# A graph transformer kernel: the first layer's down product in rounded passes throughout, buffers regrouped, and one GpSimd sum moved

**Profile.** The page is one execution under the profiler, slowest core; times in us unless marked ns, Lnnn a source line. Parts: engine busy times, 40 slices in busy tenths (PEclk is TensorE's granted clock), DMA queues, the critical chain, the costliest instruction groups (busy, mean ns, idle before and its releaser), DMA issues. The chain is left out here.

```text
span 2880.8 us, 117560 instructions
## 1 busy us (share of the span) xinstructions
PE 2645.6 (92%) x44480; PEld 2411.5 (84%) x44480; DVE 2012.6 (70%) x6103; ACT 1924.5 (67%) x5044; POOL 1620.0 (56%) x2677
## 2 busy tenths in 40 slices
PE   7999999978888888869999999999999999999956
PEld 5777777767777777759999999999999999999955
DVE  6887788844444444447777777877777888888868
ACT  4666666644444444437888888788787778888734
POOL 6777777610000000016888885666666677777755
PEclk9999999999999999989999999999999999999989
DMA  3111111000000000020000011100000100000003
GB/s 92 38 39 38 39 37 37 22 8 13 13 13 13 13 13 13 13 78 25 25 26 25 25 36 45 32 9 9 9 9 8 34 26 9 9 9 9 8 8 109
DMA packets 110837, 74.60 MB, mean 26 GB/s; under 512 B 51504, under 2 KB 109360, under 8 KB 110512
## 3 DMA queue, kind: packets, MB, share of 16 engines
q1 hardware_dynamic: 96800, 61.03, 7.3%
q10 hardware_dynamic: 13968, 12.72, 1.5%
HBM read 51.68 MB, written 22.02 MB: 26 GB/s over the span
## 5 line engine op out<-in xcount | busy, mean ns | idle before, releaser
L1637 PE MATMUL g_H<-g_hT_upper,g_w_upper 128*128 128x256 f32 x1536 | 461.4, 300 | 0.2
L1637 PE MATMUL g_H<-g_hT_upper,g_w_rest 128*128 128x256 f32 x1536 | 434.9, 283 | 0.0
L1637 PE MATMUL g_H<-g_hT_rest,g_w_upper 128*128 128x256 f32 x1536 | 434.6, 283 | 0.0
L1665 PE MATMUL g_F<-g_w_upper,g_act_upper 128*128 128x256 f32 x1408 | 410.3, 291 | 8.2 <-DVE g_act_rest L1405 4.9
L1190 ACT ACTIVATE g_act_raw<-g_H,g_small 128x256 f32<-128x256 f32 x768 | 319.5, 471 | 124.6 <-PE g_H L1637 123.5
L762 POOL COPY l_xt<-seq 128x64 f32 x256 | 60.5, 236 | 599.6 <-PE l_O L773 595.9
L1665 PE MATMUL g_F<-g_w_upper,g_act_rest 128*128 128x256 f32 x1408 | 395.8, 281 | 0.0
L1665 PE MATMUL g_F<-g_w_rest,g_act_upper 128*128 128x256 f32 x1408 | 395.1, 281 | 0.0
L330 ACT ACTIVATE a_probs<-a_S,a_nmax 128x256 f32<-128x256 f32 x512 | 236.7, 480 | 120.8 <-DVE a_nmax L424 87.9
L1405 DVE TENSOR_TENSOR g_act_rest<-g_act_raw,g_act_upper 128x512 fp32r<-128x512 f32 x352 | 267.9, 762 | 46.1 <-ACT g_act_upper L1195 40.5
L801 ACT ACTIVATE l_ic<-l_G 128x128 f32<-128x128 f32 x256 | 71.1, 278 | 342.4 <-PE l_G L773 342.4
(11 more groups left out here) (224 smaller groups left out, 8305.2 us busy)
## 6 DMA issues: line engine op xcount, KB each, us to landing
gmask<-masks ACTq DMA_DIRECT2D x97, 128.0 KB, 2.0
x<-in_x_dram SPq DMA_DIRECT2D x32, 256.0 KB, 3.1
a_adj<-in_adj_dram SPq DMA_DIRECT2D x32, 256.0 KB, 2.7
hidden<-l_hs SPq DMA_DIRECT2D x512, 16.0 KB, 1.4
seq<-hidden SPq DMA_DIRECT2D x32, 256.0 KB, 2.7
out_dram<-q_res SPq DMA_DIRECT2D x32, 256.0 KB, 2.1
masks<-gmask SPq DMA_DIRECT2D x32, 128.0 KB, 1.7
g_w_raw<-in_L_gnn_W_dram SPq DMA_DIRECT2D x6, 512.0 KB, 3.9
```

The lines of the kernel that those rows point to most:

```text
L1637: last = pe.matmul(hidden_bank[m // 2][:, m % 2 * N:(m % 2 + 1) * N], w[:, c, m * P:(m + 1) * P], x[:, c, :], start=(c == 0 and k == 0), s ...
L1665: last = pe.matmul(ff_bank[:, it * D:(it + 1) * D], x[:, m, it * P:(it + 1) * P], w[:, m, :], start=(m == 0 and it == 0 and k == 0), stop= ...
```

**Starting point.**

| What | Value |
|---|---|
| Time, median of three | 2882.18 us |
| Profiled execution: time, span | 2882.74 us, 2880.8 us |
| Mean granted TensorE clock | 0.984 |
| Busy: TensorE, VectorE, ScalarE, GpSimd | 2645.6, 2012.6, 1924.5, 1620.0 us |
| Layer 0, 1500 to 1600 us: TensorE, VectorE, ScalarE, GpSimd | 99.24, 78.57, 86.32, 82.71 us of 100 |
| Layer 1, 2000 to 2100 us: the same | 100.00, 76.63, 79.82, 66.06 us of 100 |
| Layer 2, 2500 to 2600 us: the same | 100.00, 86.23, 82.19, 78.09 us of 100 |

**Task.**

```python
def _L1_gnn_ref(node_features, adjacency_matrix, attn_w, attn_b, W1, b1, W2, b2, g1, beta1, g2, beta2):
    mask = adjacency_matrix.astype(jnp.float32) + jnp.eye(n, dtype=jnp.float32) > 0
    x = node_features
    for l in range(3):
        si = x @ attn_w[l, :d]
        sj = x @ attn_w[l, d:]
        scores = si[:, :, None] + sj[:, None, :] + attn_b[l]
        scores = jnp.where(scores >= 0, scores, 0.2 * scores)
        attn = jax.nn.softmax(jnp.where(mask, scores, -jnp.inf), axis=-1)
        agg = jnp.einsum('bij,bjd->bid', attn, x)
        h = layernorm(x + agg, g1[l], beta1[l])
        ff = jax.nn.gelu(h @ W1[l] + b1[l], approximate=False) @ W2[l] + b2[l]
        x = layernorm(h + ff, g2[l], beta2[l])
    return x
```

**Change tried.** In layer 0 the first bank is split like the others, and its down product becomes three rounded passes, run after up chunk 7 with the rest of the down chunks. `aw_first` gets its own buffer. To make room, the second product buffer (whose content nobody reads; only the accumulated sums are used) is laid on `probsT`, with waits added ahead of the write of `probsT`. At the start of the phase, VectorE makes the first half of the W1 split and the first aggregation's residual before the scores of graph 1's nodes. In the last layer GpSimd's `leave` sum comes ahead of the second root.

```diff
-        product = [sb(f"product{s}", [P, NT, D]) for s in range(2)]
+        product, aw_first = (sb("product", [P, NT, D]), probsT), sb("aw_first", [P, NT, D])
         act_rest, act_upper = sb("act_rest", [P, MC, N], F32R), sb("act_upper", [P, MC, N], F32R)
         act_raw = over("act_raw", [P, MC, N], act_at)
-        aw_first = over("aw_first", [P, NT, D], act_at + 4 * MC * N)
...
-        FIRST = (1, 0, 0)
         def banks(l):
-            return NB - FIRST[l]
+            return NB
-        def w2_part(l, half):
-            return slice(max(half * MC // 2, 2 * FIRST[l]), (half + 1) * MC // 2)
+        def w2_part(half):
+            return slice(half * MC // 2, (half + 1) * MC // 2)
...
 (gpsimd, body)
                     residual(*now)
+                    if gone is not None:
+                        leave(gone)
                     if behind:
                         rsqrt2(*behind)
                     if e is not None:
                         enter(e)
-                    if gone is not None:
-                        leave(gone)
                     residual_end(*now)
...
 (vector, turned)
                     dve.wait_ge(turned_ps, n + 1)
                     after(dve, agg_ps, n)
+                    if l == 0:
+                        dve.wait_ge(extra_done, min(b + 2, B) if isinstance(b, int) and b > 0 else 1 if isinstance(b, int) else b + 2)
+                    if l < L - 1 or isinstance(b, int) and b < 4:
+                        after(dve, pair_done, 2 * (n - 3))
                     dve.tensor_copy(probsT[:, :, :], turn_bank[:, :]).then_inc(turned_done, 1)
...
 (vector, start)
                     turned(*at)
+                    split_w1(0, 0)
+                    aggregated(*at)
                     pair_entered(1, 0)
                     pair_entered(1, 1)
                     as_neighbour(*soon)
-                    split_w1(0, 0)
-                    aggregated(*at)
...
 (vector, body)
-                    if FIRST[l] == 0:
-                        split_act(l, b, range(0, 1))
+                    split_act(l, b, range(0, 1))
                     if soon:
                         largest(*soon)
...
 (tensor, down)
-                        if q >= FIRST[l]:
-                            if m % 2 == 0:
-                                pe.wait_ge(act_done, before(l, banks) + b * banks(l) + q - FIRST[l] + 1)
-                            if first and q in (FIRST[l], NB // 2):
-                                pe.wait_ge(w2_done, 2 * l + q // (NB // 2) + 1)
-                            products = ((act_upper, w2_upper), (act_rest, w2_upper), (act_upper, w2_rest))
-                        else:
-                            if m % 2 == 0:
-                                pe.wait_ge(gelu_done, n * NB + q + 1)
-                            if first and m == 0:
-                                pe.wait_ge(w2_half_in, 16)
-                            products = ((act_raw, w2_raw),)
+                        if m % 2 == 0:
+                            pe.wait_ge(act_done, n * NB + m // 2 + 1)
+                        if first and m % (MC // 2) == 0:
+                            pe.wait_ge(w2_done, 2 * l + m // (MC // 2) + 1)
+                        products = ((act_upper, w2_upper), (act_rest, w2_upper), (act_upper, w2_rest))
...
 (tensor, body)
-                    early = 2 * FIRST[now[0]]
                     up(*now, range(2, 4))
                     if ahead:
                         aggregate(*ahead)
-                    if early:
-                        down(*now, range(0, early))
                     up(*now, range(4, MC))
-                    turning = 4 if early and ahead and ahead[0] == now[0] else 6
-                    down(*now, range(early, turning))
+                    turning = 4 if now[0] == 0 and ahead[0] == 0 else 6
+                    down(*now, range(0, turning))
                     if ahead:
                         turn_h(*ahead)
                     down(*now, range(turning, MC))
```

More of the change, by code:

```diff
@@ L1234, in w2_uppers @@
                     act.wait_ge((w2_half_in, net_in)[half], (l + 1) * 16)
-                    part = w2_part(l, half)
+                    part = w2_part(half)
                     act.activation(w2_upper[:, part, :], w2_raw[:, part, :], ACT.Copy).then_inc(w2_upper_done, 1)
@@ L1403, in split_act @@
                             dve.tensor_copy(act_upper[:, span, :], act_raw[:, span, :]).then_inc(upper_by_dve, 1)
-                            dve.wait_ge(upper_by_dve, before(l, dve_uppers) + b * dve_uppers(l) + q - FIRST[l] - on_act + 1)
+                            dve.wait_ge(upper_by_dve, before(l, dve_uppers) + b * dve_uppers(l) + q - on_act + 1)
                         dve.tensor_tensor(act_rest[:, span, :], act_raw[:, span, :], act_upper[:, span, :].bitcast(F32),
@@ L1649, in down @@
                         first = isinstance(b, int) and b == 0
-                        q = m // 2
-                        if q >= FIRST[l]:
-                            if m % 2 == 0:
-                                pe.wait_ge(act_done, before(l, banks) + b * banks(l) + q - FIRST[l] + 1)
-                            if first and q in (FIRST[l], NB // 2):
-                                pe.wait_ge(w2_done, 2 * l + q // (NB // 2) + 1)
-                            products = ((act_upper, w2_upper), (act_rest, w2_upper), (act_upper, w2_rest))
-                        else:
-                            if m % 2 == 0:
-                                pe.wait_ge(gelu_done, n * NB + q + 1)
-                            if first and m == 0:
-                                pe.wait_ge(w2_half_in, 16)
-                            products = ((act_raw, w2_raw),)
+                        if m % 2 == 0:
[3 more added lines that the diff above has]
+                        products = ((act_upper, w2_upper), (act_rest, w2_upper), (act_upper, w2_rest))
                         for it in range(NT):
```

**Effect.** Slower: a run takes 0.62% more time than it did.

The change makes the kernel slower: 2900.86 us (median of 4, 2896.93 to 2901.55) against 2881.99 us (the three runs of before and one more), a ratio of 1.0062 with a 95% interval from 1.0045 to 1.0080. The prediction was 2880.5 us with a range of 2868 to 2887 us.

A forecast was written before the change was run, and what follows sets the result against it. A chain from VectorE's residual to the last down chunks was taken to bound layer 0, absorbing TensorE's saving: -3 to +4 us over 32 graphs, opening about 1 us either way, last layer 0; 2880.5 us, range 2868 to 2887 us.

The forecast's parts named there:

- a chain from the residual through GpSimd's root to the last subtraction and the last down chunks: Layer 0, each graph: runs via ScalarE's first norm, fourth GELU and rounded copy; ends last, its length hardly changing.
- cheaper passes of TensorE: Layer 0: twelve rounded products (1.43 us) replace eight full-precision passes (1.72 us); 0.29 us a graph, mostly turned into waiting.
- The new waits and the shared buffer: Waits added for the buffers: own instructions finished long before, so a cost under 0.1 us.
- the length of the chain: Layer 0, residual to last down chunks: hardly changes; per graph about 0, over 32 graphs -3 to +4 us.
- the residual 0.1 to 0.2 us later: Layer 0, VectorE: 1.2 us of new work nearly fits 1.4 us idle, but the copy waits some 0.3 us for GELU.
- the norm 0.1 us earlier: Layer 0, ScalarE's first norm: may start 0.1 us earlier because ScalarE gets its third bank sooner.
- A freer ScalarE: Layer 0: banks three and four 1.7 us sooner; if the chain relaxes, 19 us saved; chance of over 0.2% faster 0.36.
- The last link: Layer 0, chain's end: norm, fourth GELU and its rounded copy lead to VectorE's subtraction, then the last down chunks.
- The opening: Start of the graph phase, reordered: moves about 1 us either way.
- The last layer: GpSimd's changed order there: TensorE waits for nothing that this order decides; counted as 0.

**Why the prediction was wrong.**

**The main cause.** The time is set in the first graph layer by a chain: VectorE's residual of the aggregation, GpSimd's first root (two numbers per partition, for the first norm), GpSimd's scaling and sum for the graph behind, and VectorE's last subtraction, which the last two down chunks wait for. The change puts a rounding copy and a subtraction of VectorE (the new pair) ahead of that residual. Counted from the graph's scores, GpSimd's root is then ready 0.48 us later (10.74 against 10.26 us), the last subtraction ends 0.47 us later (14.22 against 13.75 us), and a graph takes 15.85 instead of 15.37 us. Together with the last step (15.92 instead of 14.49 us) that is 13.3 us over 26 graphs. Taking just the new subtraction away brought the period back to 15.40 us and the kernel to 2883.6 us; keeping the full-precision product while all else of the change stayed gave 15.38 us and 2882.3 us.

**What held.** The prediction named a chain from the residual through GpSimd's root to the last subtraction and the last down chunks, and said that it, not TensorE's work, ends last. It does: in the kernels before and after and in five variants the next scores come 1.61 to 1.63 us after the end of that subtraction, so cheaper passes of TensorE gave nothing. The new waits and the shared buffer were said to cost next to nothing, and the kernel with them but without the rounded passes kept its period (15.38 us). They do make GpSimd's second root start 0.2 us later; GpSimd had 0.44 us of idle time for it, which with the new work of VectorE it no longer has.

**The step that failed: the length of the chain.** The prediction had the residual 0.1 to 0.2 us later, the norm 0.1 us earlier for a ScalarE that gets its work sooner, and the rest as it was: -3 to +4 us in all. Measured:
- The residual came 0.31 us later. The new pair itself ends at 5.13 us, ahead of TensorE's aggregation (5.84 us). But VectorE's largest score and reciprocal, which stand between the pair and the residual, now end at 6.09 us, and the residual starts at 6.30 us.
- The norm came 0.33 us later and not earlier. A freer ScalarE did help, as predicted: with the new subtraction alone left out, the norm started 0.13 us earlier than before the change (10.31 instead of 10.44 us). But right behind ScalarE stands GpSimd's root, and GpSimd was late by itself: one operation of its second root, beside the new pair, took 1.15 instead of 0.69 us. With the pair moved so that the residual was fully back at 6.00 us, the norm still started at 10.63 us and a graph took 15.72 us.
- The last link was wrong. The prediction let the norm, the fourth GELU and its rounded copy set the last subtraction, and priced it at its duration of before. They set its start alone. Its end came 0.54 to 0.55 us after the end of the GpSimd operation beside it in all seven of these kernels, so that it took 0.81 to 1.26 us. With the subtraction left out it started 0.11 us earlier than before the change (12.82 us), and ended at 13.76 us all the same.

The Trainium skill, "SBUF — State Buffer", section "SBUF: two separate sides", says that VectorE and GpSimd share one pair of ports to SBUF, that a VectorE instruction in a two-port mode, or one with two SBUF inputs beside a GpSimd instruction that reads SBUF, and the GpSimd instruction exclude each other for their whole length, and that the loser waits. The traces agree: GpSimd's operation beside the new subtraction became 0.46 us longer and ended 0.55 us after it (1615.99 against 1615.44 us), as the last subtraction ends 0.55 us after GpSimd's sum. By that rule the new copy and subtraction (0.44 and 0.69 us) may keep GpSimd off for up to 1.1 us, an estimate; measured were 0.64 us more in GpSimd's two operations beside them.

**The opening was mis-sized.** It was given as about 1 us either way and cost 5.5 us, 4.0 of them still there without the rounded passes. The aggregation's residual now comes ahead of the score parts of graph 1, and VectorE waits 2.14 us for TensorE's aggregation before it, in which it had made those parts before. TensorE takes its work in order: scores of graph 1, the bias products, then the turn of graph 0's rows. Before and after, in the timeline:

```profile
1281.81 1.42 PE L1579 MATMUL g_S<-ident_r,g_parts 128*128 128x256 f32 x4
...
1292.79 0.63 PE L1575 MATMUL g_S<-gmask,identb 128*128 128x512 bf16 x1
...
1300.76 1.09 PE L1611 MATMUL g_A<-ident,g_r 128*128 128x128 f32 x4
```

```profile
1280.38 1.41 PE L1580 MATMUL g_S<-ident_r,g_parts 128*128 128x256 f32 x4 [15.16 <-DVE g_parts L1321]
...
1291.24 0.88 DVE L1359 SCALAR_TENSOR_TENSOR g_r<-g_A,g_small,seq 128x256 f32<-128x256 f32 x2 [2.14 <-PE g_A L1603]
...
1295.24 0.61 PE L1576 MATMUL g_S<-gmask,identb 128*128 128x512 bf16 x1 [4.04 <-DVE g_parts L1321]
...
1303.19 1.09 PE L1612 MATMUL g_A<-ident,g_r 128*128 128x128 f32 x4
```

From the first scores to the second is 11.0 us before and 14.9 us after, and the turn of the rows keeps that distance (19.0 and 22.8 us).

**The last layer was wrongly given 0.** It became 6.3 us shorter; the same move of GpSimd's sum alone, on the kernel before, gave 2876.45 us, a ratio of 0.9975. The prediction said that TensorE waits for nothing there that GpSimd's order decides. But the trace of before had one graph at 14.95 us there and at 14.71 us in the middle layer, with the same products, and among its waits of 2400 to 2700 us is one of the down chunks' weight loads for VectorE's subtraction, which the kernel after does not have (total us, times, longest):

```profile
PEld g_F L1665 <- DVE g_act_rest L1405: 4.2, 21, 0.2
```

Where the 0.24 us went, before and after (timeline, VectorE's scaling of two numbers per partition and GpSimd's leaving sum):

```profile
2499.88 1.28 POOL L1112 TENSOR_TENSOR x<-x,seq  x1
...
2500.48 0.70 DVE L1335 TENSOR_SCALAR g_small<-g_small 128x2 f32<-128x2 f32 x1
2501.10 0.15 DVE L1341 RECIPROCAL g_small<-g_small 128x2 f32<-128x2 f32 x1
2501.47 0.88 DVE L1357 SCALAR_TENSOR_TENSOR g_r<-g_A,g_small,seq 128x256 f32<-128x256 f32 x2 [0.22 <-issue]
```

```profile
2499.73 1.30 POOL L1110 TENSOR_TENSOR x<-x,seq  x1
...
2502.98 0.17 DVE L1333 TENSOR_SCALAR g_small<-g_small 128x2 f32<-128x2 f32 x1
...
2503.44 0.88 DVE L1359 SCALAR_TENSOR_TENSOR g_r<-g_A,g_small,seq 128x256 f32<-128x256 f32 x2 [0.23 <-DVE g_small L1339]
```

The scaling takes 0.70 us when it starts under GpSimd's sum and 0.17 us when that sum is over; it stands right ahead of the residual. The residual starts 6.83 us after the scores before and 6.30 us after, and the last subtraction ends at 13.12 and 12.59 us.

**The end.** Behind the last sum the profiled kernel takes 3.8 us more, in a part that the change doesn't touch. The stretches of 20 us from 2800 us before and from 2818 us after (the stretch and its length, busy time of TensorE, weight loads, VectorE, ScalarE and GpSimd, then granted clock, DMA share and GB/s):

```profile
2800.00:2820.00 20.00, 13.14 (x113) 11.26 (x112) 18.12 (x26) 9.27 (x15) 12.53 (x9) 0.94 0.30 105
```

```profile
2818.00:2838.00 20.00, 12.80 (x84) 11.45 (x85) 14.48 (x19) 8.79 (x14) 12.45 (x9) 0.74 0.30 105
```

The granted clock was 0.94 in one and 0.74 in the other: more of the stretch at 1.2 GHz. The same end took 118.9 to 121.2 us in the six kernels of the experiments, so I put no more than a part of these 3.8 us down to the change; what part stays open.

**What to carry to other kernels.**

When a profile shows an engine at 99% with a short wait in each turn of the loop, write the loop of the others as a row of starts counted from one event, and price a change by the instruction that ends that row. Work placed in an idle gap of VectorE is free only if it and everything between it and the waiting instruction end before the awaited thing arrives, and if GpSimd has nothing on the chain beside it. Where an instruction's start moves and its end doesn't, look at what the other engine ends just before. Two stages with the same products and different times per turn, as 14.95 and 14.71 us here, can point to a collision worth moving one instruction for.

**What was not expected of the hardware.**

Small operations grow most when VectorE and GpSimd meet. A VectorE scaling of 128x2 numbers took 0.17 or 0.70 us, a GpSimd power of 128x2 took 0.69 or 1.15 us, and a VectorE subtraction of 128x512 numbers took 0.81 to 1.26 us in the same place of the code. The 128x512 subtraction ended 0.54 to 0.55 us after the GpSimd operation beside it in every kernel, and the scaling of 0.70 us ended 0.02 us after GpSimd's sum. Moving GpSimd's 1.3 us sum out of the way of one of them put its next operation on another: with VectorE's new pair behind the reciprocal and GpSimd's sum behind the first root, the norm came 0.45 us earlier than in the kernel after, and the last subtraction, now 1.26 us long, gave back 0.32 us of it.
